# A pipelined decoder layer: negative mean ahead of the power, v copied behind the exponentials, queries stored by batch

## The chip, the cores and the metric

The kernel runs on one core of a Trainium2 chip. The metric is the device time of one execution in microseconds. The core has TensorE (PE), VectorE (DVE), ScalarE (ACT), GpSimd (POOL) and SyncE (SP); each runs its own instruction list in order, and they wait for each other through semaphores. In the rows "PEld" is TensorE's weight load and "SPq" an instruction on SyncE's sequencer, most of them DMA issues.

## The reference

One decoder layer over 32 batches of 64 tokens with 512 features, in float32:

```
x = x + attn(layernorm(x))          # 32 heads of latent width 4; queries from a latent of 12
x = x + cross(layernorm(x), ctx)    # per batch: 64 channels attend over 64 context channels
x = x + ffn(layernorm(x))           # 512x512 weight plus 8 low-rank additions
```

The attention takes `C_kv` (4 latents a token) as keys and as the source of the values; scores are queries times `C_kv`, halved, then softmax over 64 tokens. The cross attention takes q and v as 64x64 projections, a softmax over 128 columns and a skip projection: `skip + attention @ v`. Both layer norms that stand ahead of a product are folded in: centring by a negative mean, scaling by `rs = (var + eps) ** -0.5`.

## The kernel before

Two batches of 64 tokens make one pair on the 128 partitions; 16 pairs are worked on. Each pair goes through six phases, p0 to p5, and a step `step(r, n)` does phase k for the pair that is k steps behind, so six pairs are under way at once. `run` (in all engines' blocks) writes out steps 5 to 7, then a loop of four rounds with two steps each (8 to 15), then steps 16 to 20, in which the phases run dry. What stands ahead of step 5 is `early()`, an order written out by hand. The order of work on each engine is the order of the calls in its `step`. Buffers are double (`[u]`, u being the pair's parity), and nearly every operation counts up a semaphore of its own that others wait for: `s["x1c"]`, `s["v"]` and so on.

The names which the change and the steps below touch:

- p0: mean and variance of x (`st1`, `mv1`, VectorE), `rs1` on GpSimd.
- p1: latents on TensorE (L1121, copied to `lat` by ScalarE, L600), queries (L1127, L1135). VectorE makes `qf`, `qcp`, `qr` (L850 to L860), GpSimd splits them in three bfloat16 parts (L418, L420) and writes `ctile` (L425), the keys with their masks. TensorE turns queries (L1135) and `ctile` (L1138) into bank M[0]; ScalarE copies them to `qpart` (L607) and `cst` (L616). SyncE stores `qpart` to `q_scr` in DRAM (L280, `p1_out`) and loads it back in another layout into `qst` by six DMAs (L300, `p1_in`).
- p2: scores by batch into the wide banks W[k] (L1156; k is the half of the heads), row maxima on VectorE (L868), split in three on GpSimd (`p2_split`, L446 to L452), turned (L1169), copied by ScalarE to `mx0T` (L623), stored and loaded back into `qst` (L263, L270).
- p3: scores less maxima (`p3_scores`, L1183), exponentials (`p3_exp`, L631, tile `p`), values (L1199), sums and contexts (`pvs`, `rden`, `ctxn`, `ctxT`), output product (L1230), `x1` (L900), its statistics (L902, `mv2` at L907), then on GpSimd `p3_rstd`: epsilon added (L393, `ve`), the power (L395, `rs`), and `nmean` = minus the mean (L462).
- p4: ScalarE centres x1 (`p3_center`, L669, tile `x1c`), `p4_gv` scales g (L648) and copies v (L651) out of bank M[2], where TensorE put both (L1236, L1237). Energies (`p4_energy`, L1251) need `x1c`, `g` and bank W[1], which the exponentials of p3 with k = 1 must have read. Then maxima (L914), `nmx` (L469), exponentials `ex` (L659), turns (L1264), `pt` (L682), skip (L1278), values (L1293), `x2T` (L940).
- p5: x2 turned back (L1305), `x2s` (L690), the FFN product (L1314), `y` (L960), stored by SyncE.

On ScalarE a step's order is p1_lat, p3_center, p4_gv, p3_exp(1), p4_load, p5_x2, p1_qT, p1_c, p3_exp(0), p2_max, p4_exp twice, p3_ctx, p4_weights. On TensorE it is p1_lat, p4_gv, p1_qc, p3_scores(1), p2_scores(0), p5_x2, p4_energy, p1_cT, p3_scores(0), half of the FFN product, p2_maxT, p3_values, the rest of the product between the turns, p2_scores(1) of the next pair, p3_out, p4_skip, p4_values. On GpSimd: p1_q, p2_split, p0_rstd, p4_nmax, p5_bias, p5_rstd, p1_values, p3_rstd, p2_residual (x0b). On SyncE: loads of x, p1_out, p2_out, p1_in, p2_in, store of y.

Of the kernel before, what the change touches and what calls it, by code (L numbers as in the profile page):

```python
# [52 lines left out]
def decoder(nc, io):  # L53
# [5 lines left out]
    with es:  # L59
# [118 lines left out]
        ld_t = [sem(f"s_xT{u}") for u in range(2)]  # L178
        ld_r = [sem(f"s_xres{u}") for u in range(2)]
        ld_c = [sem(f"s_cin{u}") for u in range(2)]  # L180
        q_out = [sem(f"s_qout{u}") for u in range(2)]
        q_in = [sem(f"s_qin{u}") for u in range(2)]
        m_out = [sem(f"s_mout{u}") for u in range(2)]
        m_in = [sem(f"s_min{u}") for u in range(2)]
# [50 lines left out]
        @block.sync  # L235
        def _(sp):

            sp.dma_start(front[:], io["front"]).then_inc(s["ld_front"], 16)
            sp.dma_start(xT[1][:].rearrange("p c t -> p (c t)"), xT_d[P:2 * P, :]).then_inc(ld_t[1], 16)
            sp.dma_start(xin[1][:], x_d[P:2 * P, :]).then_inc(ld_x[1], 16)  # L240

            def p0_load(n, u):

                rows = bass.ds((n * 2 + u) * P, P)
                sp.wait_ge(s["st1"], done(n, u, 2))
                sp.nop(nofuse=True)
                sp.dma_start(xin[u][:], x_d[rows, :]).then_inc(ld_x[u], 16)
                sp.wait_ge(s["lat_ps"], done(n, u, 2))
                sp.nop(nofuse=True)
                sp.dma_start(xT[u][:].rearrange("p c t -> p (c t)"), xT_d[rows, :]).then_inc(ld_t[u], 16)  # L250

            def p2_load(n, u):

                if has(n, u, 2):
                    sp.wait_ge(s["x1"], done(n, u, 2))
                    sp.nop(nofuse=True)
                sp.dma_start(x0b[u][:], x_d[bass.ds((n * 2 + u) * P, P), :]).then_inc(ld_r[u], 16)

            def p2_out(n, u):

                sp.wait_ge(s["mx0T"], done(n, u))
                sp.nop(nofuse=True)
                sp.dma_start(m_scr[u], mx0T[u][:]).then_inc(m_out[u], 16)  # L263

            def p2_in(n, u):

                sp.wait_ge(m_out[u], nth(n, 1))
                sp.nop(nofuse=True)
                for b in range(2):
                    sp.dma_start(qst[u][64 * b + KROWS:64 * b + KALL, :],  # L270
                                 m_scr[u].rearrange("(b a h) q -> b a (h q)", b=2, a=NPART)[b]).then_inc(m_in[u], 16)

            def p1_out(n, u):

                if has(n, u, 2):
                    sp.wait_ge(q_in[u], nth(n - 1, 6))
                    sp.nop(nofuse=True)
                sp.wait_ge(s["qpart"], done(n, u))
                sp.nop(nofuse=True)
                sp.dma_start(q_scr[u].rearrange("k p q -> p k q"),  # L280
                             qpart[u][:].rearrange("p b a q -> p (b a) q")).then_inc(q_out[u], 16)

            def p1_in(n, u):

                if not has(n, u, 2):
                    sp.wait_ge(s["qst_zero"], u + 1)
                    sp.nop(nofuse=True)
                sp.wait_ge(q_out[u], nth(n, 1))
                sp.nop(nofuse=True)
                if has(n, u, 2):  # L290
                    if not has(n, u, 4):
                        sp.wait_ge(s["b0_1"], done(n, u, 2))
                        sp.nop(nofuse=True)
                    sp.wait_ge(s["b0_0"], done(n, u, 2))
                    sp.nop(nofuse=True)
                for b in range(2):
                    rows = q_scr[u][NPART * b:NPART * (b + 1)].rearrange("a (j h) q -> (a j) (h q)", j=LAT)
                    for part in range(NPART):
                        r0 = 64 * b + part * NPART * LAT
                        sp.dma_start(qst[u][r0:r0 + NPART * LAT, :], rows).then_inc(q_in[u], 16)  # L300

            def p5_store(n, u):

                sp.wait_ge(s["y"], done(n, u))
                sp.nop(nofuse=True)
                sp.dma_start(out_d[bass.ds((n * 2 + u) * P, P), :], y[u][:]).then_inc(y_out[u], 16)

            def p5_store_halves(n, u):

                for k in range(2):  # L310
                    cols, _ = half_of(k)
                    sp.wait_ge(s["y_half"], k + 1)
                    sp.nop(nofuse=True)
                    sp.dma_start(out_d[(n * 2 + u) * P:(n * 2 + u + 1) * P, cols], y[u][:, cols]).then_inc(last_out, 16)

            def early():

                p0_load(1, 0)
                p1_out(0, 0)
                p0_load(1, 1)  # L320
                p1_in(0, 0)
                sp.dma_start(bo[:], io["L0_attn_bo"].rearrange("(a n) -> a n", a=1).broadcast_to([P, D])).then_inc(s["ld_bo"], 16)
                p2_load(0, 0)
                p1_out(0, 1)
                p1_in(0, 1)
                p1_out(1, 0)
                p0_load(2, 0)
                p2_out(0, 0)
                p2_load(0, 1)
                p2_in(0, 0)  # L330
                sp.dma_start(fbias[:], io["L0_ffn_bias"].rearrange("(a n) -> a n", a=1).broadcast_to([P, D])).then_inc(s["ld_fb"], 16)
                p2_out(0, 1)
                p1_in(1, 0)
                p2_in(0, 1)
                p1_out(1, 1)
                p1_in(1, 1)
                p2_load(1, 0)
                p2_out(1, 0)
                p2_in(1, 0)

            def step(r, n):

                if n[0] is not None:
                    p0_load(n[0], r)
                if n[2] is not None:
                    p2_load(n[2], r)
                if n[1] is not None:
                    p1_out(n[1], 1 - r)
                if n[2] is not None:
                    p2_out(n[2], r)  # L350
                if n[1] is not None:
                    p1_in(n[1], 1 - r)
                if n[2] is not None:
                    p2_in(n[2], r)
                if n[5] is not None and last(n[5], 1 - r):
                    p5_store_halves(n[5], 1 - r)
                elif n[5] is not None:
                    p5_store(n[5], 1 - r)

            early()  # L360
            run(sp, step)

            sp.wait_ge(y_out[0], nth(PAIRS // 2 - 1, 1))
            sp.wait_ge(y_out[1], nth(PAIRS // 2 - 2, 1))
            sp.wait_ge(last_out, 16 * 2)

        @block.gpsimd
        def _(pool):
# [84 lines left out]

            def p3_rstd(n, u):

                if has(n, u, 2):
                    pool.wait_ge(s["rmat"], done(n, u, 2))
                    pool.wait_ge(s["g"], done(n, u, 2))
                rstd(ve2[:], mv2[u][:, 1:2], rs2[u][:], "mv2", "ve2", "rs2", n, u)
                if has(n, u, 1):  # L460
                    pool.wait_ge(s["x1c"], done(n, u, 1))
                nc.gpsimd.tensor_tensor(nmean2[:], mv2[u][:, 0:1], minus1[:], ALU.mult).then_inc(s["nmean2"], 1)  # L462

            def p4_nmax(n, u):

# [76 lines left out]
        def _(act):  # L542
# [59 lines left out]
            def p1_qT(n, u):  # L602

                act.wait_ge(s["cstT"], done(n, u))
                if has(n, u, 2):
                    act.wait_ge(q_out[u], nth(n - 1, 1))
                nc.scalar.copy(qpart[u][:].rearrange("p b a q -> p a b q"),  # L607
                               M[0][:].bitcast(BF16)[:, P:P + NPART * P].rearrange("p (a b q) -> p a b q", a=NPART, b=2))\
                    .then_inc(s["qpart"], 1)
# [29 lines left out]
                nc.scalar.copy(ctxT[0:64, :], M[1][0:64, 0:P]).then_inc(s["ctx_lo"], 1)  # L639
                nc.scalar.copy(ctxT[64:128, :], M[2][64:128, 0:P]).then_inc(s["ctx_hi"], 1)  # L640

            def p4_gv(n, u):

                act.wait_ge(s["gv"], done(n, u))
                act.wait_ge(s["rs2"], done(n, u))
                if has(n, u, 1):
                    act.wait_ge(s["xa"], done(n, u, 1))
                nc.scalar.activation(g[:], M[2][:, 0:CM], ACT.Copy, scale=rs2[u][:]).then_inc(s["g"], 1)  # L648
                if has(n, u, 2):
                    act.wait_ge(s["pv1"], done(n, u, 2))  # L650
                nc.scalar.copy(v65[u][:, :, 0:CD], M[2][:, CM:CM + P].rearrange("p (b c) -> p b c", b=2)).then_inc(s["v"], 1)  # L651
# [40 lines left out]
            def early():  # L692
# [36 lines left out]
                p3_exp(0, 1, 0)  # L729
                p3_exp(0, 1, 1)  # L730
                p3_center(0, 0)
                p4_gv(0, 0)
                p2_max(1, 0)
                p3_ctx(0, 1)
                p4_exp(0, 0, 0)
# [3 lines left out]
            def step(r, n):  # L739
# [3 lines left out]
                if n[4] is not None:  # L743
                    p3_center(n[4], r)
                if n[4] is not None:
                    p4_gv(n[4], r)
                if n[3] is not None:
                    p3_exp(n[3], 1 - r, 1)
                if n[3] is not None:
                    p4_load(n[3], 1 - r)  # L750
                if n[5] is not None:
# [764 lines left out]
```

## Time and profile before

| | us |
|---|---|
| three runs | 291.73, 293.69, 297.02 (median 293.69) |
| the profiled execution | 291.55 |
| its span in the trace | 289.7 |
| PE busy | 258.9 (89%) |
| DVE busy | 192.4 (66%) |
| ACT busy | 145.1 (50%) |
| POOL busy | 122.7 (42%) |

The span is what the trace covers, from the first instruction to the last; the execution's own time is a little longer. Busy times are sums over the span, register work and semaphore waits not counted. Times in rows of the trace are counted from the start of the span. Steps follow each other some 15.4 us apart.

### The profile page before, as it was taken

The numbers are of one execution on the slowest core, as the hardware profiler recorded it, in microseconds if no ns is written. First come the engines' busy times: TensorE is split into PE (matmuls) and PEld (weight loads), VectorE is DVE, ScalarE is ACT, GpSimd is POOL, SyncE is SP. The second block draws the span as 40 slices with busy tenths as digits, with TensorE's granted clock in tenths as the row PEclk, the third lists the DMA queues.
The fourth block names the chain that finished last, engine by engine and source line by source line (L and its number), as shares of the span: only waits on it lengthen the run. The fifth ranks groups of instructions, "written<-read, shape, count | busy, mean of one in ns | idle before, by whom it ended". The sixth has DMA issues, their size and how long they took to land.

```text
span 289.7 us, 7772 instructions
## 1 busy us (share of the span) xinstructions
PE 258.9 (89%) x2534; PEld 159.8 (55%) x2534; DVE 192.4 (66%) x409; ACT 145.1 (50%) x350; POOL 122.7 (42%) x326
## 2 busy tenths in 40 slices
PE   6759888799999999998999989998999898989796
PEld 5323554556556474646574646565564646454554
DVE  2637717686859595968677776869595857646543
ACT  2115355574656546455647273746556464554350
POOL 2742532351726354453627180817263534322122
PEclk9996999999999999999999999999999999999999
DMA  7874522314242332425251514242433122010002
GB/s 247 319 249 125 171 61 76 121 25 156 61 128 79 104 114 69 151 63 155 44 162 40 175 26 158 53 133 75 117 91 96 48 63 82 8 47 0 36 2 72
DMA packets 30599, 29.02 MB, mean 100 GB/s; under 512 B 17040, under 2 KB 19472, under 8 KB 30576
## 3 DMA queue, kind: packets, MB, share of 16 engines
q1 hardware_dynamic: 26336, 24.00, 27.7%
q10 hardware_dynamic: 4240, 4.72, 4.8%
q8 instruction: 13, 0.21, 0.3%
q14 instruction: 10, 0.08, 0.1%
HBM read 22.55 MB, written 6.16 MB: 99 GB/s over the span
## 4 chain that ended last, share of the span: by engine, by line
PE 53%; issue 13%; ACT 11%; DVE 10%; DMA 4%; POOL 3%; SPq 3%; ACTq 2%; POOLq 0%; DVEq 0%
PE bank L1314 16%; PE wide L1251 6%; ACT p L631 5%; PE bank L1199 4%; PE wide L1264 4%; DVE x L900 3%; DVE st L902 3%; DMA qst<-q_scr 3%; SPq L300 2%; PE wide L1156 2%; PE bank L1079 2%; PE wide L1183 2%; PE bank L1206 2%; PE bank L1230 2%; PE bank L1220 2%
## 5 line engine op out<-in xcount | busy, mean ns | idle before, releaser
L1314 PE MATMUL bank<-weff,x2T 128*128 128x512 f32 x120 | 60.7, 607 | 0.8 <-ACT x2s L690 0.8
L393 POOL TENSOR_TENSOR ve<-mv,epsc 128x1 f32<-128x1 f32 x48 | 9.2, 191 | 109.0 <-DVE mv L907 104.3
L868 DVE TENSOR_REDUCE mx<-wide 128x16 f32<-128x1024 f32 x32 | 38.9, 1221 | 14.2 <-PE wide L1156 14.1
L631 ACT ACTIVATE p<-wide,zero 128x1024 f32<-128x1024 f32 x32 | 35.9, 1123 | 2.0 <-PE wide L1183 2.0
L659 ACT ACTIVATE ex<-wide,nmx 128x128 f32<-128x128 f32 x128 | 34.5, 375 | 1.6 <-POOL nmx L469 1.5
L1314 PEld LDWEIGHTS bank<-weff,x2T 128*128 128x128 f32 x120 | 20.1, 189 | 22.1 <-issue 19.0
L1251 PE MATMUL wide<-g,x1c 64*128 64x128 f32 x256 | 18.6, 285 | 10.7 <-ACT p L631 9.3
L395 POOL TENSOR_TENSOR rs<-ve,mhalf 128x1 f32<-128x1 f32 x48 | 26.4, 551 | 3.8
L892 DVE COPY pvs<-bank 128x512 f32<-128x512 f32 x16 | 11.1, 692 | 19.8 <-PE bank L1199 19.8
L914 DVE TENSOR_REDUCE mx<-wide 128x8 f32<-128x1024 f32 x16 | 19.6, 1225 | 6.7 <-PE wide L1251 6.7
L1251 PEld LDWEIGHTS wide<-g,x1c 64*128 64x128 f32 x256 | 15.6, 187 | 14.4 <-ACT p L631 12.6
L484 POOL TENSOR_TENSOR x2b<-x2s,fbias 128x512 f32<-128x512 f32 x16 | 20.4, 1274 | 6.2 <-ACT x2s L690 6.2
L600 ACT COPY lat<-bank 128x128 f32<-128x128 f32 x14 | 3.7, 267 | 37.6 <-PE bank L1121 37.6
L408 POOL TENSOR_TENSOR x0b<-x0b,cvec 128x512 f32<-128x512 f32 x16 | 20.4, 1274 | 2.5 <-DVE cvec L812 2.5
L607 ACT COPY qpart<-bank 128x384 bf16<-128x384 bf16 x16 | 7.7, 481 | 27.1 <-PE bank L1138 27.1
L1278 PEld LDWEIGHTS bank<-rmat,x1c 128*128 128x128 f32 x128 | 16.8, 192 | 7.7 <-issue 7.7
L1264 PE MATMUL wide<-identf,ex 128*128 128x128 f32 x128 | 19.9, 279 | 0.1
L1264 PEld LDWEIGHTS wide<-identf,ex 128*128 128x128 f32 x128 | 14.7, 141 | 8.6 <-issue 7.7
L669 ACT ACTIVATE x1c<-x,nmean 128x512 f32<-128x512 f32 x16 | 11.6, 722 | 15.2 <-POOL nmean L462 15.2
L1293 PE MATMUL wide<-v,pt 128*64 128x65 f32 x512 | 18.4, 225 | 0.8 <-ACT pt L682 0.8
L1230 PE MATMUL bank<-mout,ctxT 128*128 128x512 f32 x32 | 17.9, 640 | 1.1 <-ACT ctxT L640 1.1
L639 ACT COPY ctxT<-bank 64x128 f32<-64x128 f32 x16 | 4.1, 259 | 29.0 <-PE bank L1220 29.0
(141 smaller groups left out, 503.3 us busy)
## 6 DMA issues: line engine op xcount, KB each, us to landing
qst<-q_scr SPq DMA_DIRECT2D x96, 48.0 KB
x0b<-in_x SPq DMA_DIRECT2D x16, 256.0 KB, 2.7
xT<-in_x_turned SPq DMA_DIRECT2D x15, 256.0 KB, 2.9
xin<-in_x SPq DMA_DIRECT2D x15, 256.0 KB, 2.8
out_y<-y SPq DMA_DIRECT2D x15, 256.0 KB, 2.0
q_scr<-qpart SPq DMA_DIRECT2D x16, 96.0 KB, 2.0
wo<-in_L_attn_Wo ACTq DMA_DIRECT2D x1, 1024.0 KB, 7.9
fw<-in_L_ffn_W ACTq DMA_DIRECT2D x2, 512.0 KB, 4.7
```

The costliest lines, as they stand in the source:

```text
L395: nc.gpsimd.tensor_tensor(out, ve, mhalf[:], ALU.pow).then_inc(s[rs_done], 1)
L408: nc.gpsimd.tensor_tensor(x0b[u][:], x0b[u][:], cvec[:], ALU.add).then_inc(s["x0b"], 1)
L484: nc.gpsimd.tensor_tensor(x2b[:], x2s[:], fbias[:], ALU.add).then_inc(s["x2b"], 1)
L631: nc.scalar.activation(p0[:, cols], W[k][:], ACT.Exp, bias=zero[:], scale=float(LAT) ** -0.5).then_inc(s[f"e0_{k}"], 1)
L659: fin = nc.scalar.activation(ex[:, b, c * P:(c + 1) * P], W[1][:, b * 512 + c * P:b * 512 + (c + 1) * P], ACT.Exp, bias=nmx1[:, b, c:c + 1 ...
L868: nc.vector.tensor_reduce(mx0[u][:, :, half], W[k][:].rearrange("p (b h c) -> p b h c", b=2, c=S), AX_X, ALU.max)\
L914: nc.vector.tensor_reduce(mx1[:].rearrange("p b c -> p (b c)"), W[1][:].rearrange("p (c m) -> p c m", m=CM), AX_X, ALU.max).then_inc(s["mx ...
L1230: mm(M[2][:], ctxT[:], mout[:], start=True, stop=True).then_inc(s["o"], 1)
L1251: ins = mm(W[1][:, col:col + P], x1c[u][rows, c * P:(c + 1) * P], g[rows, :], start=True, stop=True)
L1264: ins = tr(W[0][:, b * 512 + c * P:b * 512 + (c + 1) * P], ex[:, b, c * P:(c + 1) * P], identf[:])
L1293: ins = mm(W[0][rows, col:col + CD + 1], pt[:, b, c * P + 64 * f:c * P + 64 * f + 64], v65[u][:, b, :], start=True, stop=True)
L1314: ins = mm(M[3][:, 0:D], x2T[u][:, c, :], weff[:, c], start=(c == 0), stop=(c == DC - 1))
```

## The change

Three edits, all in the order or the size of work; no arithmetic is changed.

1. `p3_rstd` on GpSimd: the negative mean is computed first, ahead of the epsilon and the power, with its own waits (`x1c` of the pair before, `mv2`).
2. ScalarE: `p4_gv` becomes `p4_g` and `p4_v`. `p4_g` stays in its place, `p4_v` goes behind the exponentials of the half k = 1 (in `early()` it stays directly behind `p4_g`).
3. SyncE: the store of `qpart` becomes one DMA per batch, each with a semaphore of its own; the six loads of `p1_in` wait in two groups of three, each for its batch's store. ScalarE waits for both before it writes `qpart` again.

```diff
-        q_out = [sem(f"s_qout{u}") for u in range(2)]
+        q_out = [[sem(f"s_qout{u}{b}") for b in range(2)] for u in range(2)]
@@ SyncE, p1_out
-                sp.dma_start(q_scr[u].rearrange("k p q -> p k q"),
-                             qpart[u][:].rearrange("p b a q -> p (b a) q")).then_inc(q_out[u], 16)
+                for b in range(2):
+                    sp.dma_start(q_scr[u][NPART * b:NPART * (b + 1)].rearrange("k p q -> p k q"), qpart[u][:, b]).then_inc(q_out[u][b], 16)
@@ SyncE, p1_in
-                sp.wait_ge(q_out[u], nth(n, 1))
-                sp.nop(nofuse=True)
                 if has(n, u, 2):
                     if not has(n, u, 4):
                         sp.wait_ge(s["b0_1"], done(n, u, 2))
@@
                 for b in range(2):
+                    sp.wait_ge(q_out[u][b], nth(n, 1))
+                    sp.nop(nofuse=True)
                     rows = q_scr[u][NPART * b:NPART * (b + 1)].rearrange("a (j h) q -> (a j) (h q)", j=LAT)
@@ GpSimd
             def p3_rstd(n, u):
 
+                if has(n, u, 1):
+                    pool.wait_ge(s["x1c"], done(n, u, 1))
+                pool.wait_ge(s["mv2"], done(n, u))
+                nc.gpsimd.tensor_tensor(nmean2[:], mv2[u][:, 0:1], minus1[:], ALU.mult).then_inc(s["nmean2"], 1)
                 if has(n, u, 2):
                     pool.wait_ge(s["rmat"], done(n, u, 2))
                     pool.wait_ge(s["g"], done(n, u, 2))
                 rstd(ve2[:], mv2[u][:, 1:2], rs2[u][:], "mv2", "ve2", "rs2", n, u)
-                if has(n, u, 1):
-                    pool.wait_ge(s["x1c"], done(n, u, 1))
-                nc.gpsimd.tensor_tensor(nmean2[:], mv2[u][:, 0:1], minus1[:], ALU.mult).then_inc(s["nmean2"], 1)
@@ ScalarE, p1_qT
-                    act.wait_ge(q_out[u], nth(n - 1, 1))
+                    act.wait_ge(q_out[u][0], nth(n - 1, 1))
+                    act.wait_ge(q_out[u][1], nth(n - 1, 1))
@@ ScalarE
-            def p4_gv(n, u):
+            def p4_g(n, u):
@@
                 nc.scalar.activation(g[:], M[2][:, 0:CM], ACT.Copy, scale=rs2[u][:]).then_inc(s["g"], 1)
+
+            def p4_v(n, u):
+
+                act.wait_ge(s["gv"], done(n, u))
                 if has(n, u, 2):
                     act.wait_ge(s["pv1"], done(n, u, 2))
                 nc.scalar.copy(v65[u][:, :, 0:CD], M[2][:, CM:CM + P].rearrange("p (b c) -> p b c", b=2)).then_inc(s["v"], 1)
@@ ScalarE, step
-                    p4_gv(n[4], r)
+                    p4_g(n[4], r)
                 if n[3] is not None:
                     p3_exp(n[3], 1 - r, 1)
+                if n[4] is not None:
+                    p4_v(n[4], r)
```

## Rows read from the trace of the kernel before

**Rows 1.** The page's chain that ended last, shares of the span by engine.
```profile
PE 53%; issue 13%; ACT 11%; DVE 10%; DMA 4%; POOL 3%; SPq 3%; ACTq 2%; POOLq 0%; DVEq 0%
```

**Rows 2.** The page's costliest groups: busy, mean ns | idle before, releaser.
```profile
L1251 PE MATMUL wide<-g,x1c 64*128 64x128 f32 x256 | 18.6, 285 | 10.7 <-ACT p L631 9.3
...
L669 ACT ACTIVATE x1c<-x,nmean 128x512 f32<-128x512 f32 x16 | 11.6, 722 | 15.2 <-POOL nmean L462 15.2
```

**Rows 3.** Timeline of POOL: start, duration in us, instruction, idle before and releaser.
```profile
149.80 0.19 POOL L393 TENSOR_TENSOR ve<-mv,epsc 128x1 f32<-128x1 f32 x1 [6.84 <-DVE mv L907]
150.07 0.55 POOL L395 TENSOR_TENSOR rs<-ve,mhalf 128x1 f32<-128x1 f32 x1
150.58 0.19 POOL L462 TENSOR_TENSOR nmean<-mv,minus 128x1 f32<-128x1 f32 x1
...
153.71 0.46 POOL L425 TENSOR_TENSOR ctile<-qcp,half 128x36 bf16<-128x36 bf16 x2
...
169.07 0.46 POOL L425 TENSOR_TENSOR ctile<-qcp,half 128x36 bf16<-128x36 bf16 x2
```

**Rows 4.** Timeline of ACT in the same step.
```profile
150.27 0.27 ACT L600 COPY lat<-bank 128x128 f32<-128x128 f32 x1 [3.03 <-PE bank L1121]
150.81 0.72 ACT L669 ACTIVATE x1c<-x,nmean 128x512 f32<-128x512 f32 x1 [0.27 <-POOL nmean L462]
...
151.69 0.26 ACT L651 COPY v<-bank 128x128 f32<-128x128 f32 x1
...
151.83 1.12 ACT L631 ACTIVATE p<-wide,zero 128x1024 f32<-128x1024 f32 x1
...
156.74 0.26 ACT L623 COPY mx0T<-bank 96x128 bf16<-96x128 bf16 x1 [0.47 <-PE bank L1169]
```

**Rows 5.** Timeline of PE in this step and the next.
```profile
150.91 0.60 PE L1183 MATMUL wide<-qst,cst 103*128 103x512 bf16 x2
...
153.01 1.16 PE L1251 MATMUL wide<-g,x1c 64*128 64x128 f32 x16 [0.57 <-ACT p L631]
...
154.28 0.22 PE L1138 MATMUL bank<-ident,ctile 128*128 128x128 bf16 x1
...
161.65 0.41 PE L1156 MATMUL wide<-cst,qst 36*128 36x64 bf16 x16 [0.19 <-DMA qst<-q_scr]
...
168.57 1.16 PE L1251 MATMUL wide<-g,x1c 64*128 64x128 f32 x16 [0.81 <-ACT p L631]
...
169.85 0.22 PE L1138 MATMUL bank<-ident,ctile 128*128 128x128 bf16 x1
```

**Rows 6.** Timeline of DVE: the first and the last of ten rows.
```profile
146.85 1.23 DVE L868 TENSOR_REDUCE mx<-wide 128x16 f32<-128x1024 f32 x1 [0.97 <-PE wide L1156]
...
152.27 0.29 DVE L860 TENSOR_TENSOR qr<-qf,qcp 128x132 f32<-128x132 f32 x1
```

**Rows 7.** The chain of waits in order of time, 154 to 162 us: start, us, what.
```profile
157.47 0.04 SPq L288
...
159.63 1.98 DMA qst<-q_scr
```

**Rows 8.** Timeline of SyncE's queue in the same step: the query store.
```profile
155.17 0.38 SPq L280 DMA_DIRECT2D q_scr<-qpart  x1
```

**Rows 9.** Line 280, all 16 query stores: issue to landing.
```profile
DMA to landing us min/median/max: 2.0/2.0/4.4
```

**Rows 10.** Timeline of PE: energies of step 18, as the last but one.
```profile
260.16 1.16 PE L1251 MATMUL wide<-g,x1c 64*128 64x128 f32 x16 [0.70 <-ACT p L631]
```

**Rows 11.** Line 1251: what its idle engines waited for: us in total, times.
```profile
  ACT g L648: 1.4, 1
```

**Rows 12.** Timeline of SyncE's queue at the start: first store and its loads.
```profile
12.74 0.38 SPq L280 DMA_DIRECT2D q_scr<-qpart  x1
...
17.22 2.35 SPq L300 DMA_DIRECT2D qst<-q_scr  x6
```

**Rows 13.** Timeline of PE at the start: the first scores.
```profile
21.33 1.03 PE L1156 MATMUL wide<-cst,qst 36*128 36x64 bf16 x32 [3.19 <-issue]
```

More of the change, by code:

```diff
@@ L731, in early @@
                 p3_center(0, 0)
-                p4_gv(0, 0)
+                p4_g(0, 0)
+                p4_v(0, 0)
                 p2_max(1, 0)
```

## The prediction

> **What bounds the kernel now.** I read the page's chain of waits first [rows 1]. TensorE holds 53% of the chain, but ScalarE, VectorE, DMA and "issue" all have a part: the steady state is a ring of engines, with TensorE nearly full inside it. The costliest groups then say where TensorE still stands idle [rows 2]: 9.3 us in all, 14 times, 0.66 us each, ahead of the energies (p4_energy), until the exponentials of the high score half (`p<-wide`, p3_exp with k = 1) are done. The same list shows ScalarE waiting for `nmean` ahead of the centring of x1. That is the place at which the change aims, so I followed one step of some 15.5 us on each engine.
>
> GpSimd runs epsilon, power, negative mean (`ve`, `rs`, `nmean`) from 149.80 on, and `nmean` starts at 150.58 [rows 3]. ScalarE has finished `lat` at 150.54 and stands idle until x1c at 150.81; g follows, then v at 151.69 and the exponentials at 151.83 [rows 4]. They end at 152.95, and the energies start at 153.01 after 0.57 us of idle TensorE; in the next step the idle time is 0.81 us [rows 5]. The loop's two steps alternate so.
>
> Two other things in the same step are nearly late. First the chain behind VectorE. VectorE works from the reduction at 146.85 to the end of `qr` at 152.56 with hardly a gap [rows 6]; GpSimd then splits the queries and ends `ctile` at 154.17, and TensorE turns it at 154.28 [rows 3, 5]. With 0.05 us for the semaphore, that turn could come 0.06 us earlier and no more. In the next step `ctile` ends at 169.53 and the turn starts at 169.85, so there 0.27 us are free. Second, the query round trip: ScalarE's `mx0T` at 156.74, its store, the six loads on SyncE's queue, the last of them issued at 159.63 and on its way for 1.98 us [rows 7], and TensorE waiting for it 0.19 us at 161.65 [rows 5]. Those scores open VectorE's next chain. So scores, VectorE, GpSimd, `ctile`, maxima, loads, scores is a closed ring, and an earlier energy helps only as far as `ctile` lets it.
>
> **Negative mean first.** It starts where `ve` did, 0.78 us earlier. ScalarE's `lat` at 150.27 isn't moved, so x1c can start at 150.54 at the earliest: 0.27 us gained. The power ends some 0.15 us later than before (start to start of one such small operation), at 150.77; g needs it, and in a loop step g would follow x1c at about 151.17, so this is covered by x1c itself. If that cover were gone it would cost these 0.15 us. rmat and x0b come after and have room.
>
> **v behind the high exponentials.** From v's start to the exponentials' is 0.14 us [rows 4], so these could start 0.41 us earlier. But they also wait for the scores, which end at 150.91 + 0.60 = 151.51 [rows 5]; with 0.03 us for the signal, 151.54 against 151.83, 0.29 us gained. What is queued behind v now is x2s, needed by VectorE and the ffn product over a microsecond later, and the turn of the maxima waits for v only at 156.5: priced at nothing, at most 0.14 us per step if x2s were late.
>
> So the energies move 0.29 us in the tight step and more in the other, but the turn of `ctile` moves 0.06 and 0.27 us. The loop has four steps of either kind: 4 x 0.06 + 4 x 0.27 = 1.3 us. Three whole steps written out around it have some 0.2 us each (I take 0.6, between the two kinds). The first step is already held by `ctile`. Together 1.9 us; the bounds are 0 and, if `ctile` did not bind, 11 steps of 0.3 to 0.5 us, about 4.5 us.
>
> The drain is better. In the last three steps there is no `lat` and no `ctile`. Where the idle time ahead of the energies is 0.70 us [rows 10], nmean and v together bring 0.78 + 0.14 = 0.92 us less what g must wait for the power; idle time is the smaller number, so the energies gain 0.70, twice. In the last step TensorE waits 1.4 us for g [rows 11]. Before, g starts 0.78 + 0.19 + 0.03 + 0.64 = 1.64 us after `ve` would; now it waits for the power, 0.15 + 0.27 + 0.55 + 0.05 = 1.02 us [rows 3]: 0.62 us. Sum of the drain 0.70 + 0.70 + 0.62 = 2.0 us (1.2 to 2.3).
>
> **Queries stored by batch.** One 96 KB store becomes two of 48 KB. The second issue adds about 0.4 us to SyncE at 155.6 [rows 8], with the maxima's store not before 157.0: covered by over a microsecond. A store lands 2.0 us after its issue at best and in the median [rows 9], the second one then by about 157.6, and the second batch's loads don't start before 158.8: covered, until it lands 1.2 us late. The extra wait on ScalarE ahead of `qpart` lies before the 0.47 us of idle time ahead of `mx0T` [rows 4]. The additional wait in the middle of the six loads is not covered. From the register work at 157.47 [rows 7] to the end of such a wait is 0.14 us, and the last load is issued that much later; the scores already wait for it. Eight loop steps make 1.1 us, four written out, where the count is a constant, about 0.07 each or 0.3: a loss of 1.4 us (0.6 to 2). No row has a load group with a wait inside it; the pair ahead of the group is the nearest.
>
> **Start.** There the first store is issued at 12.74 and the loads at 17.22 [rows 12], with TensorE idle for 3.19 us ahead of the scores that need them [rows 13]. The landing took 4.4 us, 2.4 above the quiet 2.0 [rows 9]. If that excess is the store's own packets among the weights', half of it ends with batch 0, at about 15.9; its loads run while batch 1 still lands at 17.2, and the last load is issued 1.1 us earlier. If it is the queue ahead, nothing is gained and 0.1 lost. I take the middle, 0.6 us. The Trainium skill ("DMA: Bandwidth & Descriptors", Rules for kernel authors) speaks against the split: transfers under 64 KB pay mostly overhead and should be made one. The trace agrees in so far as a 96 KB store needs about the same 2.0 us whenever the queues are quiet; by the rule the start would gain nothing and the sum would be 0.6 us smaller.
>
> **Sum.** 0.6 start + 1.9 steady - 1.4 waits among the loads + 2.0 drain = 3.1 us. The profiled execution took 291.55 us, so 288.4 on its own scale. It lies at the bottom of the three times shown (291.73 to 297.02), 2.1 us below their median of 293.69; against that median I say 290.5.
>
> **Rivals.** (a) The ring isn't closed by `ctile`: VectorE and GpSimd come earlier with the rest, and the energies' gain passes whole. For: only 0.05 to 0.32 us separate them, and idle TensorE sums to 9.3 us. Against: VectorE has no gap from 146.85 to 152.56. Then 4.5 + 2.0 + 0.6 - 1.4 = 5.7 us, 288.0 in the median's scale. 15%. (b) The split gives all of it back: the waits cost 2 us, the start nothing, steady steps nothing, leaving the drain's 2.0: 293.7. 20%. (c) Slower: the second store becomes the last to land. Its place is the wait ahead of the second batch's loads; it decides from 3.2 us after the second issue on. The 4.4 us at the start shows that a landing can take so long under traffic, but the steady median of 2.0 speaks against. At 4.4 us in every one of 12 steps it costs 1.2 us each, 14.4 less the 3.1 of the sum: 305 us. 5%. (d) The new order of GpSimd does nothing, since `lat` still keeps ScalarE from x1c and the scores keep the exponentials: all 11 steady steps gain the 0.06 us of the tight ones, 0.7 in place of 1.9, so 1.9 us in all and 291.8. 10%, near the forecast.
>
> **Numbers.** The forecast (gain of 2 to 5 us) has 50%. The range 286.5 to 294.0 leaves out the far ends of (a) and (c) and takes in the scatter of the three times before, whose lowest is 2 us below the median. A measurement of this kernel can tell about 2%, 5.9 us. The forecast is half of that. Faster by over 2% needs (a) at its full size: 9%. Slower by over 2% needs (c): 6%. Within 2%: 85%.
>
> **What would show it.** Right: `nmean` before `ve`, x1c directly behind `lat`, no v between g and the exponentials, idle TensorE ahead of the energies down to 0.3 us or less, and a new idle time, up to 0.3 us, ahead of the turn of `ctile`, released by GpSimd; scores still released by the load, now 0.1 us longer after `mx0T`; the last three energies 0.6 to 0.7 us nearer to the step before. At the start, loads of batch 0 before 17 us. Wrong: the wait ahead of the second batch's loads being a real wait for a landing, the idle time ahead of the energies unchanged, or VectorE's chain shorter than 5.6 us, which would let rival (a) through.

## The result and the profile after

The changed kernel takes 289.25 us in the median (288.63 to 289.53, 4 runs), the kernel before 292.88 us beside it. Some executions of a kernel take over 1.5% longer than its fastest, as the one of 297.02 us before, and the ratio leaves them out. It is 0.9868 with a 95% interval of 0.983 to 0.9907: 1.3% or 3.9 us faster (the two medians lie 3.6 us apart). That is clear of the noise and within 2%. The profiled execution took 289.02 us, against 291.55 before: its span fell from 289.7 to 287.2 us. So the two traces account for 2.5 us, just under the 2.7 to 5.0 us of the interval. The profiled execution of the kernel before was faster than its four timed runs (291.73 to 297.02); I take the rest of the 3.9 us for this scatter, which no trace shows.

The chain by engine from the page of the changed kernel, then the energies and x1c from the list of groups. The numbers behind the bar are the idle time ahead and what ended it, as in [rows 2].

```profile
PE 65%; issue 8%; DVE 8%; ACT 6%; DMA 4%; POOL 4%; SPq 3%; DVEq 0%; POOLq 0%; ACTq 0%
...
L1260 PE MATMUL wide<-g,x1c 64*128 64x128 f32 x256 | 18.6, 285 | 4.2 <-ACT p L633 3.4 <-ACT g L650 0.8
...
L675 ACT ACTIVATE x1c<-x,nmean 128x512 f32<-128x512 f32 x16 | 11.6, 724 | 7.8 <-POOL nmean L459 7.8
```

TensorE's share of the chain rose from 53% [rows 1] to 65%, and its idle time ahead of the energies fell from 10.7 to 4.2 us. That is 6.5 us less, and the kernel is only 2.5 us shorter in the same pair of traces. A good part of the rest stands in the view of the line that turns `ctile` (before, GpSimd kept that line waiting once, for 0.2 us):

```profile
its engine sat idle before it (us, times) until:
  POOL ctile L425: 2.8, 12
```

and in one step of the timeline. First GpSimd, then ScalarE, then TensorE; columns as in [rows 3]:

```profile
150.04 0.19 POOL L459 TENSOR_TENSOR nmean<-mv,minus 128x1 f32<-128x1 f32 x1 [6.68 <-DVE mv L916]
150.18 0.19 POOL L393 TENSOR_TENSOR ve<-mv,epsc 128x1 f32<-128x1 f32 x1
150.45 0.55 POOL L395 TENSOR_TENSOR rs<-ve,mhalf 128x1 f32<-128x1 f32 x1
...
153.94 0.45 POOL L425 TENSOR_TENSOR ctile<-qcp,half 128x36 bf16<-128x36 bf16 x2
```

```profile
150.51 0.27 ACT L601 COPY lat<-bank 128x128 f32<-128x128 f32 x1 [3.09 <-PE bank L1130]
150.67 0.72 ACT L675 ACTIVATE x1c<-x,nmean 128x512 f32<-128x512 f32 x1
151.29 0.36 ACT L650 ACTIVATE g<-bank,rs 128x128 f32<-128x128 f32 x1
151.79 1.11 ACT L633 ACTIVATE p<-wide,zero 128x1024 f32<-128x1024 f32 x1
...
152.80 0.26 ACT L657 COPY v<-bank 128x128 f32<-128x128 f32 x1
```

```profile
151.16 0.60 PE L1192 MATMUL wide<-qst,cst 103*128 103x512 bf16 x2
...
152.96 1.16 PE L1260 MATMUL wide<-g,x1c 64*128 64x128 f32 x16 [0.28 <-ACT p L633]
...
154.45 0.23 PE L1147 MATMUL bank<-ident,ctile 128*128 128x128 bf16 x1
...
161.93 0.41 PE L1165 MATMUL wide<-cst,qst 36*128 36x64 bf16 x16 [0.25 <-DMA qst<-q_scr]
```

x1c now starts right behind `lat`, without the 0.27 us of [rows 4]. The exponentials start 0.03 us after the scores end (151.16 + 0.60 = 151.76). The energies wait 0.28 us in each of these steps, where it was 0.57 and 0.81 [rows 5]. But from the energies to the turn of `ctile` it is 1.49 us and not 1.27: `ctile` ends at 154.39, and the turn comes 0.06 us later. The energies moved forward by more than the work behind them could follow. At the other end of the step the scores wait for the query loads as before.

On SyncE's queue, from the chain of waits in order of time, the six loads with the new wait among them:

```profile
158.62 0.35 SPq L300
158.97 0.05 issue
159.02 0.02 SPq L296
159.04 0.03 issue
159.07 0.31 SPq L300
...
159.83 2.06 DMA qst<-q_scr
```

The load behind the wait takes 0.31 us on the sequencer in place of 0.35, and starts 0.45 us after the one before where 0.41 is usual. The group of six lasts 2.34 us; before it was 2.33. The wait costs nothing that can be seen. Query stores of 48 KB land as follows (line 281, all 32):

```profile
DMA to landing us min/median/max: 1.7/1.8/5.3
```

I measured the parts of each execution by two marks, the starts of the turn of `ctile` in step 5 and in step 16. Between them lie 11 steady steps; behind them come the drain and the end. The table is worked out from the timelines; "store to loads" is the time at the start from the first query store's issue to the first load's.

| kernel | 11 steps | 16th turn to end | store to loads, start |
|---|---|---|---|
| before | 169.56 | 58.20 | 4.48 |
| changed | 168.30 | 56.20 | 4.80 |

The steady steps gave 1.26 us and the drain 2.00. The start was 0.76 us later (fifth turn at 62.70 and not 61.94), of which 0.43 us had arisen before the first store was issued (13.17 and not 12.74), on instructions that the change doesn't touch.

### The profile page after: what moved, and what is told of

Same layout as the page of the kernel before. It is cut to its first block, busy times and chain, and to the rows that moved or that the text cites. A ratio compares the mean times of both kernels' runs of the same rounds, so it can differ in the third digit from the quotient of the medians.

```text
span 287.2 us, 7837 instructions
## 1 busy us (share of the span) xinstructions
PE 259.2 (90%) x2534; PEld 159.3 (55%) x2534; DVE 192.3 (67%) x409; ACT 145.7 (51%) x350; POOL 122.4 (43%) x326
## 4 chain that ended last, share of the span: by engine, by line
PE 65%; issue 8%; DVE 8%; ACT 6%; DMA 4%; POOL 4%; SPq 3%; DVEq 0%; POOLq 0%; ACTq 0%
PE bank L1323 16%; PE bank L1239 6%; PE wide L1302 6%; PE bank L1287 5%; PE bank L1208 4%; PE wide L1273 4%; PE wide L1260 3%; PE wide L1192 3%; DMA qst<-q_scr 3%; SPq L300 2%; ACT p L633 2%; PE bank L1088 2%; PE wide L1165 2%; PE bank L1215 2%; PE bank L1229 2%
## 5 line engine op out<-in xcount | busy, mean ns | idle before, releaser
L459 POOL TENSOR_TENSOR nmean<-mv,minus 128x1 f32<-128x1 f32 x16 | 3.0, 190 | 103.7 <-DVE mv L916 103.7
L1302 PEld LDWEIGHTS wide<-v,pt 128*64 128x64 f32 x512 | 16.2, 137 | 3.3 <-ACT pt L688 0.9
```

What stands on the lines that cost most here:

```text
L1302: ins = mm(W[0][rows, col:col + CD + 1], pt[:, b, c * P + 64 * f:c * P + 64 * f + 64], v65[u][:, b, :], start=True, stop=True)
```

## The experiments

**The two orders without the split** (with the edits of `q_out`, `p1_in` and `p1_qT` that belong to it).

```diff
-                for b in range(2):
-                    sp.dma_start(q_scr[u][NPART * b:NPART * (b + 1)].rearrange("k p q -> p k q"), qpart[u][:, b]).then_inc(q_out[u][b], 16)
+                sp.dma_start(q_scr[u].rearrange("k p q -> p k q"),
+                             qpart[u][:].rearrange("p b a q -> p (b a) q")).then_inc(q_out[u], 16)
```

> The whole change without the split store: negative mean first, v behind the exponentials, one 96 KB store per pair. Theory 1 (the two orders carry the gain, the split costs the start some 0.3 us and nothing else, since the wait among the loads hides behind the issue of the load before it): about 0.3 us faster than the full change, so 4 us faster than before; in the profile the time from the first store's issue to the first loads is 4.5 us again and not 4.8, steps keep their 15.3 to 15.4 us. Theory 2 (the split helps the steady steps): slower than the full change by 1 us or more. Theory 3 (the forecast's): 1.4 us faster in the steady steps than the full change, 0.6 slower at the start.

289.49 us, ratio to before 0.9903 (0.9866 to 0.994); steady 168.39, drain 56.12 us. The steady steps differ by 0.09 us in all from those of the full change, so the split neither helps nor costs there, and both theory 2 and theory 3 fall. Theory 1 fell too in its part on the start: with the single store it took 5.01 us from store to loads, more than the 4.80 with two. The trace that had suggested a loss was showing scatter.

**The split alone.**

```diff
-        q_out = [sem(f"s_qout{u}") for u in range(2)]
+        q_out = [[sem(f"s_qout{u}{b}") for b in range(2)] for u in range(2)]
```

with the edits of `p1_out`, `p1_in` and `p1_qT` that belong to it.

> The split store alone, both orders as before. Theory 1: 0.3 us slower than before, all of it ahead of the first scores; each of the steady steps as long as before (15.3 and 15.6 us). Theory 2: 1 us or more faster. The forecast's view: 1.4 less 0.6, so 0.8 us slower, with 0.14 us more between the maxima's store and the last query load in each loop step.

292.69 us, ratio 0.9978 (0.9942 to 1.0013): no difference that can be told. Steady 169.73, drain 58.29 us, each within 0.2 us of the kernel before; store to loads 4.04 us. The load group lasts 2.34 us again, so the 0.14 us per step of the forecast aren't there. Over the profiles of all kernels here, one store took 4.31 to 5.01 us to the loads (seven kernels, mean 4.55) and two took 4.00 to 4.80 (six kernels, mean 4.31). From the first store to the first scores it was 8.38 to 9.06 us with one (mean 8.64) and 8.20 to 8.96 with two (mean 8.61): no gain that shows.

**The negative mean first, alone**, and **v behind the exponentials, alone** (`p4_g` and `p4_v` are the two halves of `p4_gv`, as in the change).

```diff
+                if has(n, u, 1):
+                    pool.wait_ge(s["x1c"], done(n, u, 1))
+                pool.wait_ge(s["mv2"], done(n, u))
+                nc.gpsimd.tensor_tensor(nmean2[:], mv2[u][:, 0:1], minus1[:], ALU.mult).then_inc(s["nmean2"], 1)
                 if has(n, u, 2):
                     pool.wait_ge(s["rmat"], done(n, u, 2))
                     pool.wait_ge(s["g"], done(n, u, 2))
                 rstd(ve2[:], mv2[u][:, 1:2], rs2[u][:], "mv2", "ve2", "rs2", n, u)
-                if has(n, u, 1):
-                    pool.wait_ge(s["x1c"], done(n, u, 1))
-                nc.gpsimd.tensor_tensor(nmean2[:], mv2[u][:, 0:1], minus1[:], ALU.mult).then_inc(s["nmean2"], 1)
```

> The negative mean first, alone. If the turn of ctile and the scores set the limits, this one edit brings nearly all: the exponentials come 0.27 us earlier in the tight steps and about 0.5 in the others, against 0.29 and 0.5 with v moved too; in the drain 0.6 of 0.7 us. So 3.5 to 4 us faster than before. If v ahead of the exponentials is the larger part, under 2 us.

```diff
-                    p4_gv(n[4], r)
+                    p4_g(n[4], r)
                 if n[3] is not None:
                     p3_exp(n[3], 1 - r, 1)
+                if n[4] is not None:
+                    p4_v(n[4], r)
```

> v behind the exponentials, alone. The exponentials come 0.14 us earlier (start of v to start of the exponentials before). If ctile limits the tight steps, they gain 0.06 us and the others 0.14; with 0.14 in each of two drain steps about 1.4 us faster than before. If the gains of the two orders simply add up to the whole, this is what the negative mean alone leaves of 4 us.

The negative mean alone: 290.11 us, ratio 0.9903 (0.9861 to 0.9945); steady 168.12, drain 56.52. v alone: 291.62 us, ratio 0.9956 (0.992 to 0.9991), drain 57.87. Its profiled execution ran at a lower clock (0.977), and one of its steps was disturbed (16.87 us); its other ten sum to 152.87 us, against 153.98 for the same ten before, 152.76 with the negative mean alone and 152.86 with all edits. So in the steady steps either order brings 1.1 to 1.2 us in those ten, and both together bring no more; for v this rests on the one trace at the lower clock. In the drain they do add: 1.68 and 0.33 us give the 2.00 of the full change. It looks like a second limit in the steady steps right behind the first, which the drain, having no `ctile`, doesn't have. The next edit tests it.

**Two small operations ahead of ctile.** This tests whether the ring is closed there.

```diff
                 pool.wait_ge(s["ql"], done(n, u))
+                for i in range(2):
+                    nc.gpsimd.tensor_tensor(spare[i][:], epsc[:], minus1[:], ALU.mult)
                 for b in range(2):
```

> The changed kernel with two small GpSimd operations of one element a partition each (0.19 us, 0.15 from start to start) put right ahead of ctile; their result isn't used. If ctile closes the ring, every step is 0.30 us longer: 3.3 us over the 11 steady steps, and some 0.6 at the start and the first steps where it lies on the path. If the ring is open (rival a), TensorE has 0.3 us of idle time ahead of the energies to give, and the time stays within 1 us of the changed kernel.

293.24 us, ratio to before 1.0026 (0.9994 to 1.0057), some 4 us slower than the changed kernel: rival (a) falls. The steady steps take 172.16 us, 3.86 more, 0.35 per step for 0.28 us of GpSimd's time (where the other 0.07 come from, I didn't follow). GpSimd, then TensorE in that kernel:

```profile
156.07 0.33 POOL L426 TENSOR_TENSOR spare<-epsc,minus 128x1 f32<-128x1 f32 x2
156.35 0.45 POOL L428 TENSOR_TENSOR ctile<-qcp,half 128x36 bf16<-128x36 bf16 x2
```

```profile
155.08 1.16 PE L1263 MATMUL wide<-g,x1c 64*128 64x128 f32 x16 [0.28 <-ACT p L636]
...
156.86 0.23 PE L1150 MATMUL bank<-ident,ctile 128*128 128x128 bf16 x1 [0.35 <-POOL ctile L428]
```

The idle time ahead of the energies is 0.28 us as ever; what was added stands behind them, ahead of the turn: in two steps of the loop it is 1.78 and 1.94 us from the energies to the turn, against 1.49 and 1.57 in the changed kernel. Nothing in the step wins it back. Two operations on an engine that is busy 43% of the time cost more than the two traces show for the whole change.

**A wait ahead of every load.**

```diff
                     for part in range(NPART):
+                        if part:
+                            sp.wait_ge(q_out[u][b], nth(n, 1))
+                            sp.nop(nofuse=True)
```

> The changed kernel with a wait and its register work ahead of every one of the six query loads, and not of two only. If such a wait is hidden by the issue of the load before it (the load behind the wait took 0.31 us on the queue and not 0.36), the six take 2.34 us as ever and steps stay at 15.25 to 15.4 us. If each of the four more costs the 0.14 us of the forecast, they take 2.9 us and each loop step is 0.5 us longer: 4 us slower.

288.76 us in its one run, steady 168.48, drain 56.21: as the changed kernel. In the chain of waits in order of time the loads of that kernel are:

```profile
157.35 0.32 SPq L303
...
157.71 0.02 SPq L301
157.73 0.03 issue
157.76 0.32 SPq L303
...
158.16 0.31 SPq L303
...
158.57 0.32 SPq L303
...
158.97 0.32 SPq L303
```

A load starts every 0.40 to 0.41 us with a wait between each two, as without.

**The query loads ahead of the maxima's store.** If the ring is closed at `ctile`, it can also be shortened in the other arm, where the scores wait for the loads and the loads for `mx0T`'s store, which stands ahead of them on SyncE only by order.

```diff
+                if n[1] is not None:
+                    p1_in(n[1], 1 - r)
                 if n[2] is not None:
                     p2_out(n[2], r)
-                if n[1] is not None:
-                    p1_in(n[1], 1 - r)
```

> The changed kernel with one more edit on SyncE: in each step the query loads (p1_in) are issued ahead of the maxima's store (p2_out) and no longer behind it. Theory 1 (the ring turn of ctile, maxima, store, six loads, scores, VectorE, GpSimd, turn of ctile sets the step): the last load is issued some 0.6 us earlier after the turn of ctile (5.1 and not 5.74), the scores then follow TensorE's own work at 7.3 and not 7.4 to 7.6, and a step is 0.15 us shorter: 1.5 us faster than the changed kernel, 5 us faster than before. Rival (VectorE's or TensorE's work alone sets the step): no change from the changed kernel. Rival 2 (the maxima now come late and p3's scores wait for them): slower.

285.32 us, ratio to before 0.9756 (0.9714 to 0.9797): 2.4% faster than before. The changed kernel was timed in another round; against it this one is 1.1% faster by the two ratios and 1.4% by the medians. The steady steps fell to 165.36 us. SyncE's queue and TensorE in one step, whose turn of `ctile` starts at 152.61:

```profile
153.57 0.91 SPq L281 DMA_DIRECT2D q_scr<-qpart  x2
155.32 2.34 SPq L300 DMA_DIRECT2D qst<-q_scr  x6
157.76 0.31 SPq L263 DMA_DIRECT2D m_scr<-mx0T  x1
```

```profile
159.76 0.41 PE L1165 MATMUL wide<-cst,qst 36*128 36x64 bf16 x16
```

The last load's issue ends 5.05 us after the turn (5.74 before the edit), and the scores start at 7.15, without a wait. I had expected them at 7.3 and a gain of 0.15 us a step; it was 0.27, since the waits for the landing had been longer (scores at 7.37 to 7.65 in the changed kernel, 7.46 on average) and TensorE's own work ends sooner than I had read from the ends of its turns.

**The same with one store**, and **the same with only the negative mean first** (v in its old place, one store), with the diffs shown above.

> The same, with the queries stored by one transfer. If the split had a use, it would be here, where the first loads wait for the landing and not for the maxima: with one store the first loads start 0.2 us later. Theory 1: the last load is issued at 5.3 us and is still early enough, so equal to the split version within 0.2%. Rival: every step 0.2 us longer, 2 us slower than with two stores.

> Only the negative mean first, with the query loads ahead of the maxima's store; v where it was, one store. If v's move and the split bring nothing in the steady steps, these take 165.3 us from the fifth turn of ctile to the last, as with all edits, and only the drain is 0.3 us longer: within 0.2% of that version, about 2.3% faster than before.

With one store 285.75 us, ratio 0.9755 (0.9723 to 0.9787), steady 165.27: no difference from two stores. (Its profiled execution took 288.76 us; the 3 us above the median lie ahead of the fifth turn.) The loads start 0.3 us later and are still early enough, so the split has no use here either. With the negative mean alone 286.63 us, ratio 0.9766 (0.9687 to 0.9845); steady 165.57, drain 56.28. It falls behind by some 0.35 us in the drain, about as expected.

**SyncE's order in the kernel before** (the swap on SyncE and nothing else).

> The kernel before with the query loads ahead of the maxima's store and nothing else. The scores come 0.1 to 0.3 us earlier in each step. If the two arms (energies late by GpSimd's order, scores late by SyncE's) are in one ring and each gives its own time, the steady steps lose some 0.2 us each, 2 us in all, 0.7% faster than before. If the energies alone hold the step, nothing.

289.33 us, ratio 0.983 (0.9764 to 0.9896), steady 166.58, drain 58.11. It brings 2.98 us in the steady steps, more than the 2 expected, and as much as it brings on top of the change (2.94); in the drain it brings 0.09. As a whole it comes out level with the three edits of the change (289.25 us, ratio 0.9868). The two arms add up: neither hides the other, since they lie one behind the other in one ring.

**TensorE's order on top.** The low half of p3's scores ahead of the turns.

```diff
+                if n[3] is not None and n[2] is not None:
+                    p3_scores(n[3], 1 - r, 0)
                 if n[1] is not None:
                     p1_cT(n[1], 1 - r)
-                if n[3] is not None and n[2] is not None:
-                    p3_scores(n[3], 1 - r, 0)
```

> The loads ahead of the maxima's store, and on TensorE the low half of p3's scores ahead of the turns of the queries and of ctile. Theory 1: the turn of ctile no longer waits for GpSimd (0.07 to 0.35 us per step gone), TensorE keeps only the 0.28 us ahead of the energies; steps of 15.0 to 15.1 us in place of 15.35: 3 to 4 us faster than the changed kernel. Rival: the query round trip, now started 0.4 us later, makes the scores wait again, and nothing is won over the version with SyncE's order alone.

285.59 us, ratio 0.9768 (0.972 to 0.9817): nothing is won over SyncE's order alone, yet not for the rival's reason. Its profiled execution took 291.77 us at a lower clock (0.971), 4 us of it in one disturbed step of 19.06. The undisturbed steps of the loop take 14.97 and 15.04 us by turns, against 14.96 and 15.11. In them the turn of `ctile` no longer waits for GpSimd and the scores don't wait for loads. The chain in order of time shows what took their place:

```profile
160.09 0.27 ACT cst L618
160.36 1.02 ACT p L633
161.52 1.07 PE bank L1208 x8
```

ScalarE copies `qpart` and `cst` ahead of the low exponentials; now that the turns come later, so do these, and p3's values on TensorE (L1208) wait for the exponentials. From the turn of the maxima to the values it is 0.37 us, where it was 0.15 without this edit: 0.22 us lost, against the 0.22 and 0.30 that the turn of `ctile` had waited. Theory 1 was right on `ctile` and wrong on what it would bring: a third limit lay less than 0.1 us behind.

## Why the prediction was right, and where its steps missed

The forecast was a gain of 3.1 us, 290.5 us, and within 2%. It came out at 289.25, inside the range; the traces give 2.5 us and the runs 3.9. The total was close in part by luck: the forecast was 0.6 + 1.9 - 1.4 + 2.0, and the traces show 0 + 1.26 + 0 + 2.00, less 0.76 by which the start came later in this pair. Two gains that were too large met a loss that wasn't there.

- **The drain**: 2.0 us forecast, 2.00 measured. Its terms were idle times of TensorE with nothing else near behind them. The idle time for g in the last step fell from 1.4 to 0.8 us, the 0.62 of the sum. The idle times of the two steps before it, 0.77 and 0.70 us, are gone.
- **The ring**: the claim that `ctile` would take over was right, and the two small operations show it. The idle time ahead of the energies fell in the 11 steady steps to 0.28 us, as written ("0.3 us or less"), and the new wait stands where it was expected: in all of them the turn comes 0.05 or 0.06 us after `ctile`'s end.
- **Size of the steady gain**: "Together 1.9 us" was too much; 1.26 in the changed kernel, 1.44 with the negative mean alone. The turns had the room that I read, but the scores started 7.46 us after the turn on average and not 7.40. Over 11 steps that is the missing 0.7 us. The loads open the scores, and about half of the 0.06 us lies ahead of them: TensorE turns the maxima 2.25 us after the turn of `ctile` in place of 2.21, and the last load's issue ends at 5.72 in place of 5.69. The rest lies between that issue and the scores, in landings whose scatter from step to step is larger. The cause of neither was tried.
- **v behind the exponentials**: I priced the step by the bound of the scores (0.29 us), but didn't say that 0.27 of it came from the negative mean already [rows 4]. In the steady steps v's move brings nothing on top.
- **"The additional wait in the middle of the six loads is not covered"**: this step failed. A loss of 1.4 us was forecast; it was 0, with one wait among the six loads and with five. I took 0.14 us from the wait ahead of the group, where the sequencer has no load in issue. Behind a load such a wait doesn't lengthen the pace of 0.41 us.
- **The start**: this step failed too. 0.6 us forecast, as the middle between a landing excess that halves with the bytes and one that stays. The profiles put the first loads 0.2 us earlier on average and the first scores not earlier at all (8.61 against 8.64 us from the store), in a scatter of 0.7 us. In the changed kernel's own trace they started at 17.97, and not before 17 as the signs had it. By the Trainium skill (DMA: Bandwidth & Descriptors, Rules for kernel authors) transfers under 64 KB pay mostly overhead and should be made one. The landings agree: 2.0 us for 96 KB and 1.8 us for 48 KB.
- **Rivals**: (a) was ruled out by the two operations ahead of `ctile`, (b) and (c) by the split alone. (d) was the nearest to the steady steps as they came out, 1.26 us lying between its 0.7 and the forecast's 1.9, though x1c did move.

## What to carry to other kernels

When an idle time is to be removed, follow the work behind it until something else is late and price the edit by that distance, not by the idle time: in the 11 steady steps 4.4 us of idle time went and 1.3 us of it arrived, while in the drain 2.1 went and 2.0 arrived. Two edits that bring the same instruction forward don't add up if the next limit lies within reach of either, while two edits in different arms of one ring did here (2.98 us alone, 2.94 on top). Look at what an in-order DMA queue does before the transfer that someone waits for: here one swap of two calls brought more in the steady steps than the three edits of the change (2.98 against 1.26 us), and about as much in all.

## What was new about the hardware

A semaphore wait with register work, for a count already reached, cost nothing between two DMA issues on SyncE's queue here: the loads kept their pace of 0.41 us and their own time fell from 0.36 to 0.32 us. The same pair ahead of the first load lies open in the chain, at about 0.1 us. Halving a 96 KB store brought its landing from 2.0 to 1.8 us only. At the start, with the weights on their way, the same single store took from 4.3 to 5.0 us to its loads in seven kernels whose edits don't touch the instructions up to there.
